# A six-layer kernel on one core: shared expert behind the offsets, first layer begun with its tokens, identity products on TensorE at each layer's front

## The chip, the cores and the metric

One Trainium2 chip; the kernel runs on one of its cores. The metric is device time in microseconds (us), the median over timed executions. One execution was also profiled; every row below is of that one. Engines: PE is TensorE (PEld its weight load), DVE is VectorE, ACT is ScalarE, POOL is GpSimd, SP is the engine that issues most DMAs.

## What is computed

```python
x = L0_attn_X                                       # (8, 256, 128) fp32: 2048 tokens of 128
x = x + 0.5 * _L0_ffn_ref(_layernorm(x), ...)       # layer 1 "glu"
x = x + _L0_attn_ref(_layernorm(x), ...)            # layer 2 "attn"
x = x + 0.5 * _L0_ffn_ref(_layernorm(x), ...)       # layer 3 "glu", same weights as layer 1
x = x + 0.5 * _L1_ffn_ref(_layernorm(x), ...)       # layer 4 "mlp"
x = x + _L1_attn_ref(_layernorm(x), ...)            # layer 5 "rwkv"
x = x + 0.5 * _L1_ffn_ref(_layernorm(x), ...)       # layer 6 "mlp", same weights as layer 4
```

`_L0_ffn_ref` is a mixture of 8 experts, 2 per token, each `((t @ W0 + b0) * silu(t @ W1 + b1)) @ W2 + b2` with 512 hidden columns. `_L1_ffn_ref` has 8 experts of the form `gelu(t @ W1 + b1) @ W2 + b2`, again 2 per token, plus a shared expert `0.5 * gelu(t @ shared_W + shared_b)` for every token, and ends with a norm of its own. The attention layer is causal with a window of 32 keys and 4 sink keys. All is fp32.

## The kernel before

The six layers run one after another over one resident array `x_tok` (128 partitions, 16 groups of tokens, 128 columns). Each engine has one instruction stream in the order written; semaphores carry every dependence between engines.

A feed-forward layer ("moe" in the code, kinds `glu` and `mlp`) has a front and a tile loop. The front, over NBLK = 4 blocks of 512 tokens: DVE takes moments (L281 to L286), POOL the power for the reciprocal deviation (L269), DVE normalises into `xm_tok` (L294), SP stores that to the table `xn_rows` in DRAM (L322). PE transposes the block (`enter`, L453, four transpositions against the identity), ACT copies it out of PSUM (L394), and PE multiplies it with the gate weights (`gates`, L460). The order on PE is `enter(0)`, `enter(1)`, `gates(0)`, `enter(2)`, `gates(1)`, and so on. From the logits (L574 or L577) DVE picks two experts per token and ranks the tokens of each expert by a running count (`incl`, L591). PE turns the last column of `incl` into offsets and totals (L482, L483); DVE makes from these the list of each tile's expert (`te_i`), on which SP waits for the weight loads, and the one-hot pieces (L621 to L625), which PE multiplies into the slot table in four pieces (L489). From the table come the indices (L628, L629) on which POOL gathers the first tiles' rows (L348).

The tile loop runs over NTILE = 39 tiles of 128 slots. PE transposes the gathered rows (L497), multiplies them up (L509 and L512; `mlp` has L512 only) and down (L521) in four chunks, three chunks apart, and transposes back (L528); ACT applies the activation (L422), DVE the gate product (L650) and the copy out (L657), POOL scatters (L355). Weights stand in a ring of five tiles, gathered rows in one of six.

In an `mlp` layer PE multiplies the shared expert for all four blocks (L475 for the bias row, L477 for the four products) after the gate products and ahead of its wait for `incl`. ACT applies its Gelu block by block (L403). PSUM banks 0 to 3 hold it, bank 4 offsets, totals and table, bank 5 the logits, banks 6 and 7 the transpositions.

At the start SP issues the four loads of `x_tok` (L1527), then, in this order, the gate weights of `glu` and of `mlp`, `shared_raw`, `gate_bias`, four more, `attn_raw` (which lies in the space of `y_in`) and last four loads of `shared_row`, an element per descriptor (L1540). All of the small ones count on one semaphore, `small_in`. Ahead of the first layer DVE waits for all eleven and builds the attention masks and some constants (L1602 to L1622); `const_ready` then lets PE begin. In the first layer POOL splits the attention weights into a rounded part and a rest (`attn_weights`, L364 and L367, three times each) between the norm and the gathers.

Of the kernel before, what the change touches and what calls it, by code (L numbers as in the profile page):

```python
# [12 lines left out]
P = 128  # L13
# [5 lines left out]
E = 8  # L19
# [96 lines left out]
def build_program(nc, x_in, glu_pack, glu_gate, glu_gate_b, mlp_pack, mlp_gate, mlp_shared, mlp_rows,  # L116
                  attn_pack, rwkv_pack, rwkv_cols, out, stages=("glu", "attn", "glu", "mlp", "rwkv", "mlp")):
    ctx = ExitStack()
    with ctx:
# [199 lines left out]
        def moe_sp(sp, n, st, m):  # L319
# [6 lines left out]
            if n == 0:  # L326
                zero_values(sp)
# [32 lines left out]
        def attn_weights(pool):  # L360
            pool.wait_ge(sem("attn_in"), 16)
            for c in range(OCOL // 512):
                cols = slice(c * 512, (c + 1) * 512)
                pool.tensor_tensor(ah[:, cols], attn_raw[:, cols], one[:, :].broadcast_to([P, 512]),  # L364
                                   ALU.mult).then_inc(sem("attn_w_ready"), 1)
                pool.wait_ge(sem("attn_w_ready"), 2 * c + 1)
                pool.tensor_tensor(al[:, cols], attn_raw[:, cols], ah[:, cols].bitcast(F32),  # L367
                                   ALU.subtract).then_inc(sem("attn_w_ready"), 1)

        def moe_pool(pool, n, st, m):  # L370
            for b in range(NBLK):
                rstd_pool(pool, st, "_in", b, b % 2)
            if n == 0:
                attn_weights(pool)
# [71 lines left out]
        def moe_pe(pe, n, st, m):  # L446
# [19 lines left out]
            pe.wait_ge(sem("const_ready"), 1)  # L466
            enter(0)
            for b in range(NBLK):
                if b + 1 < NBLK:
                    enter(b + 1)  # L470
                ins = gates(b)
            ins.then_inc(sem(st + "_logits"), 1)
            if not m.gated:
                for b in range(NBLK):
                    nc.tensor.matmul(banks[b][:, :], ones_sq[0:1, :], shared_row[0:1, :], start=True, stop=False)  # L475
                    for t in range(TPB):
                        ins = nc.tensor.matmul(banks[b][:, t * P:(t + 1) * P], xT_sb[:, b, t * P:(t + 1) * P],  # L477
                                               shared_raw[:, 0:D], start=False, stop=t == TPB - 1)
                    ins.then_inc(sem(st + "_shared"), 1)

# [3 lines left out]
                sem(st + "_offs"), 1)  # L484
            for i in range(PIECES):
# [4 lines left out]
            ins.then_inc(sem(st + "_table"), 1)  # L490

# [54 lines left out]

        def moe_dve(v, n, st, m):
# [22 lines left out]
            weights8 = w8[:, :].unsqueeze(2).broadcast_to(wide)  # L570
# [88 lines left out]
            for j in range(NTILE):  # L659
                for c in range(HC):  # L660
                    chunk(j, c)
                    if c == 1 and j >= 2:
                        tile_out(j - 2)
# [1013 lines left out]
```

## Time and profile before

| what | us |
|---|---|
| median of 3 timed runs | 1111.09 |
| lowest and highest of them | 1110.9, 1112.58 |
| the profiled execution | 1110.58 |
| its span, first to last instruction | 1108.8 |
| first layer's first tile transposed | 63.3 |
| third layer's first tile transposed | 452.46 |
| fourth layer's first tile transposed | 645.95 |
| mean granted clock of PE over the span | 0.859 |

The profiled execution is one of many; the span leaves out 1.8 us around the first and last instruction. The granted clock is a share of 2.4 GHz: it is 1.00 or 0.50 (1.2 GHz) at any moment, and a value between the two in a stretch says how much of it went by at either. A fp32 product of 128x128 by 128x128 is two records on PE, a transposition one.

### The profile page before, as it was taken

Reading aid. Unit: us, or ns where it says so; the run is one execution under the profiler, and the core shown is the slowest. Engines: PE = TensorE matmul, PEld = TensorE weight load, DVE = VectorE, ACT = ScalarE, POOL = GpSimd, SP = SyncE. Lnnn points to the kernel's source line nnn. Section 1 sums busy time; section 2 is a strip of 40 time slices with the busy share of each in tenths; the row PEclk is TensorE's granted clock in tenths of the full one; section 3 lists DMA queues with packets and bytes.
Section 4 is the critical chain, followed back from the end, with each engine's and each line's share of the span. In section 5 each row is a group of like instructions: output and inputs, shape, how many; then the busy total and the mean of one; then the engine's idle time right before and its main releaser. Section 6 shows DMA issues by size and latency. Waiting matters only on the chain.

```text
span 1108.8 us, 17251 instructions
## 1 busy us (share of the span) xinstructions
PE 794.3 (72%) x5220; PEld 682.3 (62%) x5220; DVE 539.4 (49%) x1633; ACT 447.2 (40%) x1259; POOL 433.6 (39%) x448
## 2 busy tenths in 40 slices
PE   0589997378989865899983777774187867777750
PEld 0479997267777644799983566664034655677650
DVE  3734444777666537344446521103889643410117
ACT  0035554144444320355550135654087331255640
POOL 1256663012122211466641056663363210466631
PEclk9999999688989995799995579998598985699985
DMA  3559985363513003598954247775000000477752
GB/s 103 124 186 295 290 279 178 102 143 66 124 39 86 2 0 95 188 292 287 277 188 143 64 124 215 212 210 165 1 0 1 1 28 27 142 215 214 212 170 59
DMA packets 79082, 153.77 MB, mean 139 GB/s; under 512 B 11082, under 2 KB 54035, under 8 KB 78992
## 3 DMA queue, kind: packets, MB, share of 16 engines
q1 hardware_dynamic: 69008, 134.03, 40.5%
q0 software_dynamic: 9984, 18.65, 6.1%
q8 instruction: 43, 0.70, 0.3%
q14 instruction: 47, 0.39, 0.1%
HBM read 134.21 MB, written 20.25 MB: 139 GB/s over the span
## 4 chain that ended last, share of the span: by engine, by line
PE 59%; DVE 24%; issue 5%; ACT 4%; DMA 4%; POOL 2%; SPq 1%; POOLq 0%; ACTq 0%; DVEq 0%
PE bank L521 14%; PE bank L512 13%; PE bank L509 8%; PE bank L945 3%; DVE stats L281 2%; PE bank L528 2%; PE bank L460 2%; PE bank L935 2%; DVE oh_b L623 2%; PE bank L497 2%; DVE sh_tok L675 2%; DVE x_tok L675 2%; PE bank L908 2%; PE bank L1270 1%; PE bank L477 1%
## 5 line engine op out<-in xcount | busy, mean ns | idle before, releaser
L512 PE MATMUL bank<-xt,weights 128*128 128x128 f32 x1248 | 250.5, 284 | 34.4 <-ACT xt L411 26.0
L521 PE MATMUL bank<-hid,weights 128*128 128x128 f32 x1248 | 246.4, 280 | 3.4 <-issue 1.9
L348 POOL DMA_INDIRECT xg<-xn_rows,gidx x156 | 153.1, 981 | 234.3 <-DVE gidx L629 129.9
L512 PEld LDWEIGHTS bank<-xt,weights 128*128 128x128 f32 x1248 | 197.4, 199 | 41.1 <-ACT xt L411 31.4
L521 PEld LDWEIGHTS bank<-hid,weights 128*128 128x128 f32 x1248 | 192.1, 195 | 7.0 <-issue 2.9
L355 POOL DMA_INDIRECT y_rows<-yo,sidx x156 | 157.1, 1007 | 90.0 <-issue 54.6
L650 DVE SCALAR_TENSOR_TENSOR hid<-bank,weights,act_ring 128x128 f32<-128x128 f32 x312 | 108.9, 349 | 136.4 <-ACT act_ring L422 89.0
L422 ACT ACTIVATE act_ring<-bank,weights 128x128 f32<-128x128 f32 x312 | 115.8, 371 | 105.9 <-PE bank L512 90.4
L657 DVE COPY yo<-bank 128x128 f32<-128x128 f32 x156 | 44.6, 286 | 209.6 <-remote 122.5
L422 ACT ACTIVATE hid<-bank,weights 128x128 f32<-128x128 f32 x312 | 111.5, 372 | 78.7 <-PE bank L521 47.4
L509 PE MATMUL bank<-xt,weights 128*128 128x128 f32 x624 | 128.7, 289 | 4.8 <-issue 3.0
L269 POOL TENSOR_TENSOR rstd<-var_eps,neghalf 128x4 f32<-128x4 f32 x32 | 34.0, 1062 | 204.7 <-DVE var_eps L286 204.7
L509 PEld LDWEIGHTS bank<-xt,weights 128*128 128x128 f32 x624 | 96.5, 195 | 13.9 <-issue 8.4
L768 POOL TENSOR_TENSOR probs<-probs,rowinv 116x512 f32<-116x512 f32 x36 | 40.4, 1121 | 120.3 <-DVE rowinv L1041 120.3
L411 ACT ACTIVATE xt<-bank 128x128 f32<-128x128 f32 x156 | 42.4, 272 | 85.0 <-PE bank L497 84.4
L430 ACT ACTIVATE yt<-bank,weights 128x128 f32<-128x128 f32 x156 | 57.9, 371 | 12.2 <-PE bank L521 12.1
L453 PE MATMUL bank<-ident,xm_tok 128*128 128x128 f32 x64 | 17.6, 430 | 62.8 <-DVE xm_tok L294 62.8
L497 PE MATMUL bank<-ident,xg 128*128 128x128 f32 x156 | 44.2, 283 | 16.8 <-DMA xg<-xn_rows,gidx 16.8
L528 PE MATMUL bank<-ident,yt 128*128 128x128 f32 x156 | 45.4, 291 | 10.7 <-ACT yt L430 9.2
L453 PEld LDWEIGHTS bank<-ident,xm_tok 128*128 128x128 f32 x64 | 12.2, 228 | 65.0 <-issue 56.1
L489 PE MATMUL bank<-oh_a,oh_b 128*128 128x40 f32 x128 | 30.3, 384 | 26.3 <-DVE oh_a L625 26.3
L489 PEld LDWEIGHTS bank<-oh_a,oh_b 128*128 128x128 f32 x128 | 28.5, 327 | 28.1 <-DVE oh_a L625 28.1
(220 smaller groups left out, 1340.8 us busy)
## 6 DMA issues: line engine op xcount, KB each, us to landing
weights<-glu_pack SPq DMA_DIRECT2D x78, 772.5 KB
weights<-mlp_pack SPq DMA_DIRECT2D x78, 514.5 KB
v_sb<-v_rows SPq DMA_DIRECT2D x48, 180.0 KB, 6.6
y_in<-y_rows SPq DMA_DIRECT2D x32, 256.0 KB, 4.7
xn_rows<-xm_tok SPq DMA_DIRECT2D x16, 256.0 KB, 2.2
v_rows<-vd SPq DMA_DIRECT2D x16, 256.0 KB, 2.8
xg<-xn_rows,gidx POOLq DMA_INDIRECT x156
y_rows<-yo,sidx POOLq DMA_INDIRECT x156
```

What stands on the lines that cost most here:

```text
L348: pool.indirect_dma_start(out=xg[:, slot, :], out_offset=None, in_=xn_dram.ap()[:, :], in_offset=bass.IndirectOffsetOnAxis(ap=gidx[:, j:j ...
L355: pool.indirect_dma_start(out=y_dram.ap()[:, :], out_offset=bass.IndirectOffsetOnAxis(ap=sidx[:, j:j + 1], axis=0), in_=yo[:, j, :], in_of ...
L422: act.activation(dst[:, k % 4, :], banks[k % 4][:, 0:TS], m.func, bias=wt[:, j % WSLOTS, m.bias_act + c:m.bias_act + c + 1]).then_inc(sem( ...
L430: act.activation(yt[:, j % 2, :], YD[j % 2], ACT.Identity, bias=wt[:, j % WSLOTS, m.bias_out:m.bias_out + 1]).then_inc(sem(st + "_ysb"), 1)
L489: ins = nc.tensor.matmul(TABLE, oh_b[:, u, :], oh_a[:, u, :], start=u == 0, stop=u == 2 * NT - 1)
L497: nc.tensor.transpose(XT, xg[:, slot, :], ident[:, :]).then_inc(sem(st + "_gT"), 1)
L509: nc.tensor.matmul(banks[k % 4][:, TS:2 * TS], wt[:, slot, c * P:(c + 1) * P], xt[:, j % 2, :], start=True, stop=True)
L512: nc.tensor.matmul(banks[k % 4][:, 0:TS], wt[:, slot, o:o + P], xt[:, j % 2, :], start=True, stop=True).then_inc(sem(st + "_up"), 1)
L521: nc.tensor.matmul(YD[j % 2], wt[:, j % WSLOTS, o:o + P], hid[:, k % 4, :], start=c == 0, stop=c == HC - 1).then_inc(sem(st + "_dn"), 1)
L528: nc.tensor.transpose(YO, yt[:, j % 2, :], ident[:, :]).then_inc(sem(st + "_yT"), 1)
L650: nc.vector.scalar_tensor_tensor(hid[:, k % 4, :], banks[k % 4][:, TS:2 * TS], wt[:, j % WSLOTS, m.bias_lin + c:m.bias_lin + c + 1], act_r ...
L657: nc.vector.tensor_copy(yo[:, j, :], YO).then_inc(sem(st + "_yo"), 1)
```

## The change

Four things, with the names of the code:

1. In `moe_pe`, the shared expert's four blocks are a function `shared(b)`. Block 0 stays ahead of the wait for `incl`; blocks 1 and 2 go behind the offsets and totals; block 3 goes behind the slot table.
2. The first layer no longer waits for all small loads. `glu_gate` and `gate_bias` get a semaphore of their own (`first_gate_in`), on which PE waits instead of `const_ready`. The masks become a function `masks`, called after the first layer's norms and ahead of its wait for the logits; the constants a function `constants`, called after the slot indices. The loads of `shared_row` move behind the stores of `xn_rows` on SP.
3. PE multiplies the identity by itself (`warm(times)`, into the first 128 columns of bank 4): 24 times ahead of the first layer's `enter(0)`, 8 times ahead of that of the others, twice ahead of each later `enter`, and 8 times after the gate products of a `glu` layer.
4. The split of the attention weights leaves POOL and goes to DVE, one of six instructions after each of the first layer's tiles 8 to 13 (`attn_weight`).

```diff
@@ moe_sp, after the xn_rows stores of the first layer
             if n == 0:
+                for t in range(TPB):
+                    sp.dma_start(shared_row[0:1, t * D:(t + 1) * D], mlp_shared[:, D:D + 1].rearrange("d o -> o d"),
+                                 allow_slow_non_contiguous=True).then_inc(sem("small_in"), 16)
                 zero_values(sp)
@@
-        def attn_weights(pool):
-            pool.wait_ge(sem("attn_in"), 16)
-            for c in range(OCOL // 512):
-                cols = slice(c * 512, (c + 1) * 512)
-                pool.tensor_tensor(ah[:, cols], attn_raw[:, cols], one[:, :].broadcast_to([P, 512]),
-                                   ALU.mult).then_inc(sem("attn_w_ready"), 1)
-                pool.wait_ge(sem("attn_w_ready"), 2 * c + 1)
-                pool.tensor_tensor(al[:, cols], attn_raw[:, cols], ah[:, cols].bitcast(F32),
-                                   ALU.subtract).then_inc(sem("attn_w_ready"), 1)
+        def attn_weight(i):
+
+            c, rest = divmod(i, 2)
+            cols = slice(c * 512, (c + 1) * 512)
+            nc.vector.wait_ge(sem("attn_in"), 16)
+            if rest:
+                nc.vector.wait_ge(sem("attn_w_ready"), i)
+                ins = nc.vector.tensor_tensor(al[:, cols], attn_raw[:, cols], ah[:, cols].bitcast(F32), ALU.subtract)
+            else:
+                ins = nc.vector.tensor_copy(ah[:, cols], attn_raw[:, cols])
+            ins.then_inc(sem("attn_w_ready"), 1)
@@ moe_pool
-            if n == 0:
-                attn_weights(pool)
@@ moe_pe
-            pe.wait_ge(sem("const_ready"), 1)
+            if n:
+                pe.wait_ge(sem("const_ready"), 1)
+            else:
+                pe.wait_ge(sem("first_gate_in"), 32)
+            def warm(times):
+
+                for _ in range(times):
+                    nc.tensor.matmul(banks[4][:, 0:P], ident[:, :], ident[:, :], start=True, stop=True)
+
+            warm(8 if n else 24)
             enter(0)
             for b in range(NBLK):
                 if b + 1 < NBLK:
+                    warm(2)
                     enter(b + 1)
                 ins = gates(b)
+            if m.gated:
+                warm(8)
             ins.then_inc(sem(st + "_logits"), 1)
+            def shared(b):
+                nc.tensor.matmul(banks[b][:, :], ones_sq[0:1, :], shared_row[0:1, :], start=True, stop=False)
+                for t in range(TPB):
+                    ins = nc.tensor.matmul(banks[b][:, t * P:(t + 1) * P], xT_sb[:, b, t * P:(t + 1) * P],
+                                           shared_raw[:, 0:D], start=False, stop=t == TPB - 1)
+                ins.then_inc(sem(st + "_shared"), 1)
+
             if not m.gated:
-                for b in range(NBLK):
...
+                shared(0)
             pe.wait_ge(sem(st + "_incl"), st.at("_incl", 1))
             nc.tensor.matmul(OFFS, tri[:, :], incl[:, :, NT - 1], start=True, stop=True)
             nc.tensor.matmul(TOTS, ones_sq[:, :], incl[:, :, NT - 1], start=True, stop=True).then_inc(
                 sem(st + "_offs"), 1)
+            if not m.gated:
+                shared(1)
+                shared(2)
             for i in range(PIECES):
...
             ins.then_inc(sem(st + "_table"), 1)
+            if not m.gated:
+                shared(3)
@@ masks(v) and constants(v): the instructions that stood ahead of the layers, unchanged; their waits
+            v.wait_ge(sem("tables_set"), 8)
+            v.wait_ge(sem("ident_set"), 1)
...
+            v.wait_ge(sem("small_in"), 16 * 9)
@@ moe_dve, ahead of the wait for the logits
+            if n == 0:
+                masks(v)
@@ moe_dve, after the indices and the tokens' weights
+            if n == 0:
+                constants(v)
@@ moe_dve, at the end of tile j
+                if n == 0 and 8 <= j < 8 + 2 * OCOL // 512:
+                    attn_weight(j - 8)
@@ SP's loads at the start
-            sp.dma_start(gate_raw["glu"][:, :], glu_gate).then_inc(sem("small_in"), 16)
+            sp.dma_start(gate_raw["glu"][:, :], glu_gate).then_inc(sem("first_gate_in"), 16)
+            sp.dma_start(gate_bias[:, :], glu_gate_b.broadcast_to([P, E])).then_inc(sem("first_gate_in"), 16)
...
-            for t in range(TPB):
-                sp.dma_start(shared_row[0:1, t * D:(t + 1) * D], mlp_shared[:, D:D + 1].rearrange("d o -> o d"),
-                             allow_slow_non_contiguous=True).then_inc(sem("small_in"), 16)
```

## Rows read from the trace of the kernel before

**Rows 1.** Timeline, first front: start us, us, engine, line, operation, xcount [idle before <- releaser].

```profile
16.45 0.23 DVE L1602 CAST ident_r<-ident 128x128 fp32r<-128x128 f32 x1 [14.97 <-DMA shared_row<-mlp_shared]
...
20.76 0.87 DVE L281 BATCH_NORM_STATS2 stats<-x_tok 128x6 f32<-128x128 f32 x4
...
28.38 5.98 DVE L294 TENSOR_SCALAR xm_tok<-x_tok,meanvar,rstd 128x128 f32<-128x128 f32 x8
...
35.31 3.42 PE L460 MATMUL bank<-glu_gate_raw,xT_sb 128*128 128x8 f32 x16
```

**Rows 2.** DMA issues: ns and starts of the token loads, their landing, and the bias's.

```profile
L1527 SPq DMA_DIRECT2D x_tok<-x_in x4: 461/500/507, 0.8 to 2.4; - x4
...
DMA to landing us min/median/max: 2.9/3.7/4.6
...
gate_bias<-glu_gate_b SPq DMA_DIRECT2D x1, 4.0 KB, 3.5
```

**Rows 3.** Timeline, front of the third layer (`glu`).

```profile
411.96 0.69 DVE L1046 TENSOR_TENSOR x_tok<-x_tok,bank 128x512 f32<-128x512 f32 x1 [15.43 <-PE bank L950]
...
416.60 1.09 PE L453 MATMUL bank<-ident,xm_tok 128*128 128x128 f32 x4 [4.68 <-DVE xm_tok L294]
...
420.17 2.36 DVE L294 TENSOR_SCALAR xm_tok<-x_tok,meanvar,rstd 128x128 f32<-128x128 f32 x8
...
424.74 3.42 PE L460 MATMUL bank<-glu_gate_raw,xT_sb 128*128 128x8 f32 x16
...
433.30 0.59 PE L482 MATMUL bank<-incl,tri 128*128 128x8 f32 x2 [5.13 <-DVE incl L591]
...
440.39 1.90 PE L489 MATMUL bank<-oh_a,oh_b 128*128 128x40 f32 x8 [6.08 <-DVE oh_a L625]
...
448.51 0.20 DVE L628 TENSOR_SCALAR sidx<-bank 128x40 uint32<-128x40 f32 x1 [1.99 <-PE bank L489]
...
452.46 0.47 PE L497 MATMUL bank<-ident,xg 128*128 128x128 f32 x1 [3.98 <-DMA xg<-xn_rows,gidx]
```

**Rows 4.** Timeline, front of the fourth layer (`mlp`).

```profile
607.50 3.42 PE L460 MATMUL bank<-mlp_gate_raw,xT_sb 128*128 128x8 f32 x16
...
610.85 2.07 PE L475 MATMUL bank<-shared_row,ones_sq 1*128 1x512 f32 x2
...
614.86 2.07 PE L475 MATMUL bank<-shared_row,ones_sq 1*128 1x512 f32 x2
...
627.64 0.17 DVE L598 TENSOR_SCALAR over<-bank 128x8 int32<-128x8 f32 x1 [11.32 <-PE bank L483]
...
641.80 0.20 DVE L628 TENSOR_SCALAR sidx<-bank 128x40 uint32<-128x40 f32 x1 [1.99 <-PE bank L489]
...
645.95 0.47 PE L497 MATMUL bank<-ident,xg 128*128 128x128 f32 x1 [4.18 <-DMA xg<-xn_rows,gidx]
```

**Rows 5.** Windows of 5 us: busy of PE, PEld, DVE, ACT, POOL, granted clock, DMA share, GB/s.

```profile
410.00:415.00 5.00, 1.23 (x6) 0.42 (x4) 2.94 (x16) 0.60 (x1) 0.88 (x1) 0.88 0.00 0
455.00:460.00 5.00, 5.00 (x33) 5.00 (x33) 1.42 (x5) 1.64 (x5) 3.64 (x4) 0.68 0.22 52
615.00:620.00 5.00, 5.00 (x12) 2.63 (x12) 1.22 (x4) 1.70 (x3) 0.00 (x0) 0.50 0.00 0
650.00:655.00 5.00, 4.99 (x33) 4.80 (x32) 0.20 (x1) 2.44 (x7) 3.77 (x4) 0.73 0.32 60
```

**Rows 6.** Timeline of PE, first tiles of the first layer.

```profile
67.07 0.64 PE L509 MATMUL bank<-xt,weights 128*128 128x128 f32 x2
67.50 0.63 PE L512 MATMUL bank<-xt,weights 128*128 128x128 f32 x2
```

**Rows 7.** Windows of the first and the fourth layer's tile loop, columns as in rows 5.

```profile
66.00:190.00 124.00, 120.43 (x1006) 115.53 (x1005) 59.97 (x195) 67.71 (x232) 72.25 (x74) 1.00 0.80 255
648.00:764.00 116.00, 90.94 (x698) 82.72 (x696) 14.02 (x50) 69.64 (x232) 73.24 (x74) 0.98 0.69 195
```

**Rows 8.** Timeline, a VectorE instruction of 128x512 in the fourth layer.

```profile
642.75 0.68 DVE L640 TENSOR_TENSOR x_tok<-x_tok,half_beta 128x512 f32<-128x512 f32 x1
```

More of the change, by code:

```diff
@@ L544, in moe_pe, with masks, constants @@
             tile_out(NTILE - 1)
+        def masks(v):
+            v.wait_ge(sem("tables_set"), 8)
+            v.wait_ge(sem("ident_set"), 1)
+            nc.vector.tensor_copy(ident_r[:, :], ident[:, :])
+            for r in range(1, 4):
+                link(nc.vector.tensor_scalar(row_at[:, 1:2], row_at[:, 0:1], float(QW), float(-QW),
+                                             ALU.is_ge, ALU.mult))
+                link(nc.vector.tensor_tensor(row_at[:, 0:1], row_at[:, 0:1], row_at[:, 1:2], ALU.add))
+            nc.vector.tensor_scalar(seen[:, 0, :], key_at[:, :], row_at[:, 0:1], None, ALU.is_ge)
+            link(nc.vector.tensor_scalar_add(row_at[:, 1:2], row_at[:, 0:1], float(LEFT)))
+            link(nc.vector.tensor_scalar(seen[:, 1, :], key_at[:, :], row_at[:, 1:2], None, ALU.is_le))
+            link(nc.vector.tensor_tensor(seen[:, 2, :], seen[:, 0, :], seen[:, 1, :], ALU.mult))
+            for q in range(2):
+                link(nc.vector.tensor_scalar(seen[:, q, :], key_at[:, :], float(SINK + LEFT - QW * q), None, ALU.is_ge))
+                link(nc.vector.tensor_tensor(seen[:, q, :], seen[:, q, :], seen[:, 2, :], ALU.mult))
+            nc.vector.memset(seen[:, 1:3, 0:SINK], 1.0)
+            link(nc.vector.tensor_scalar_add(row_at[:, 1:2], row_at[:, 0:1], -float(SINK)))
+            link(nc.vector.tensor_scalar(seen[:, 0, 0:SINK], key_at[:, 0:SINK], row_at[:, 1:2], None, ALU.is_le))
+            nc.vector.tensor_scalar(mask[:, :, :], seen[:, :, :], -1.0, -HIDDEN, ALU.add, ALU.mult).then_inc(
+                sem("mask_ready"), 1)
+        def constants(v):
+            v.wait_ge(sem("small_in"), 16 * 9)
+            nc.vector.tensor_scalar(one_minus[:, :], mix_cols[:, C_RK:C_RK + 5], -1.0, 1.0, ALU.mult, ALU.add)
+            nc.vector.tensor_scalar_mul(half_u[:, :], mix_cols[:, C_U:C_U + 1], 0.5)
+            nc.vector.tensor_scalar_mul(half_gamma[:, :], half_gamma[:, :], 0.5)
+            nc.vector.tensor_scalar_mul(half_beta[:, :], half_beta[:, :], 0.5).then_inc(sem("const_ready"), 1)
+            v.wait_ge(sem("const_ready"), 1)
         def moe_dve(v, n, st, m):
@@ L1529, in _ @@
                     sem("x_loaded"), 16)
-            sp.dma_start(gate_raw["glu"][:, :], glu_gate).then_inc(sem("small_in"), 16)
+            sp.dma_start(gate_raw["glu"][:, :], glu_gate).then_inc(sem("first_gate_in"), 16)
+            sp.dma_start(gate_bias[:, :], glu_gate_b.broadcast_to([P, E])).then_inc(sem("first_gate_in"), 16)
             sp.dma_start(gate_raw["mlp"][:, :], mlp_gate).then_inc(sem("small_in"), 16)
             sp.dma_start(shared_raw[:, :], mlp_shared).then_inc(sem("small_in"), 16)
-            sp.dma_start(gate_bias[:, :], glu_gate_b.broadcast_to([P, E])).then_inc(sem("small_in"), 16)
             sp.dma_start(half_gamma[:, :], mlp_rows[0:1, :].broadcast_to([P, D])).then_inc(sem("small_in"), 16)
@@ L1577, in _ @@
                       allow_small_or_imprecise_dtypes=True).then_inc(sem("tables_set"), 1)
-            if stages[0] not in ("glu", "mlp"):
-                attn_weights(pool)
             for n, (st, kind) in enumerate(order):
```

30 lines of the change are left out of this document (removed).

## The prediction

> **What bounds the kernel now.** I read the chain of work that ended last first, then the timeline of each stretch ahead of a feed-forward layer's first tile (its front), then the granted clock there. The six layers run one after another, and a front is a serial passage: norm, gate logits, ranking on VectorE, slot table, first gather. What a front loses, the end loses. Three things are to be seen.
>
> In the first layer, VectorE does nothing until 16.45 us, 14.97 us of it waiting for the four tiny `shared_row` loads that are issued last; then come masks and constants, and its norm begins at 20.76 [rows 1]. The tokens have long been there: their last issue starts at 2.4 and lands at most 4.6 later, so at 7.0 [rows 2]. Two blocks of the norm's products take 5.98 us while GpSimd splits the attention weights, against 2.36 in the third layer, where it doesn't [rows 1, 3].
>
> In the two `mlp` layers TensorE runs the shared expert as soon as the logits are out, four blocks of 4.01 us (610.85 to 614.86 is one). The offsets sit behind it: VectorE waits 11.32 us for them [rows 4]. From the end of the logits (call it L) to the first tile's transposition is 645.95 - 610.92 = 35.0 us; the `glu` layer needs 452.46 - 428.16 = 24.3 [rows 3, 4]. The last layer repeats the pattern.
>
> In every front TensorE runs at 1.2 GHz: the granted clock falls in 410 to 415, ahead of the third layer's, and is 0.50 from 615 to 620 though TensorE is busy all the time [rows 5]. It rises only in the tile loop: 0.68 in 455 to 460 and 0.73 in 650 to 655 put the rises at 458.2 and 652.7, which is 4.9 and 5.9 us after the first expert products (0.85 us behind the first transposition). In the first front the column says 1.00 because nothing has changed yet; two products 0.43 us apart at 67 us show that it is 1.2 GHz there too [rows 6]. At 2.4 GHz the loop's 1006 records in 120.43 us give 0.12 each, 0.24 per product of two records [rows 7].
>
> **The change, part by part.** *First front.* VectorE's waits for the small loads leave the entry; masks come behind the norms, constants behind the slot indices. So the norm starts at 7.0. From the third layer its length is 412.65 to 422.53, some 9.9 us [rows 3], so it ends at 17; masks (with the constants 16.45 to 20.76, at most 4.3 us) end at 21.3 [rows 1]. TensorE starts once both gate loads are in: `gate_bias` takes the sixth place, issued at 3.5, landing 3.5 later: 7.0 too [rows 2]. It then multiplies the identity 24 times. At 0.43 that is 10.3 us, to 17.3. The first transpositions could have begun about 11 (4 us after the norm's start, as 412.6 to 416.6 [rows 3]), so these products are on the path. If the clock rises 4.9 to 5.9 us in, as in the loops, 11.5 to 13.8 products are done by then and the rest take 0.24: end at 14.9 to 15.3; I take 15.1. Behind it: 16 transpositions (4 in 0.85 us, less the tail of the row's 1.09), 6 identity products of 0.43 and 32 gate records of 0.214 (3.42 for 16 [rows 3]) make 3.4 + 2.6 + 6.8 = 12.8 us at 1.2 GHz, with the last result's 0.2 13.0; at 2.4 GHz 6.6. Held at 2.4, L is 21.7. The third layer shows that the clock falls again when only light work is left: TensorE stopped 4.68 us ahead of 416.60, at 411.9 [rows 3], and 0.88 in 410 to 415 is a fall at 413.8 [rows 5]. If it falls here with half the passage done, that is 3.3 + 6.4 us: L at 24.8. I take 23.0. Before, L was 35.31 + 3.42 = 38.73 [rows 1]. Term: **-15.7**; bounds -17.0 and, with no rise at all (L = 30.3), -8.4. GpSimd's splitting no longer collides with the norm; that is inside these numbers, since the norm is counted at its undisturbed length. Masks end before L, so they are covered; with L earlier than 21.3 they would cost the difference. The four `shared_row` loads and the zeroing of `v_rows` go behind the `xn_rows` stores on SP (at 17 plus 3 us of issue, landing some 7 us later); the next on SP, the weights, wait for the expert list, 8 us after L, and the constants need `shared_row` only 20 us after L. Constants stand before VectorE's first tile work, which is 5 us away. No cost.
>
> *Other three fronts.* The 8 products ahead need 3.4 us at 0.43 and lie in TensorE's wait of 412.65 to 416.60 for the norm; free, 0.5 us short of costing. Of the three pairs between blocks, the first lies in the wait for the second block's norm (9.9 us for four blocks is 2.4 to 2.5 each, and a block's transpositions take 0.85); from the second transposition on TensorE is full to L, so two pairs are on the path: 2 x 0.86 = 1.7 us at 1.2 GHz. In the `glu` layers 8 more stand in the wait for the ranking (428.16 to 433.30, 5.1 us): free. Does the clock rise? Eight products are 3.4 us of heavy work, while the loops needed 4.9 and 5.9; what follows is light, and 615 to 620 shows full but mixed work at 0.50 throughout. I take no rise: **+1.7 each, +5.1**; bounds: -2.8 each were all of it at 2.4 GHz (the norm's end 422.53 then sets L: last transpositions, copy and gates, about 2.8 us behind it, 425.3 instead of 428.16).
>
> *Shared expert.* With one block (4.0 us) ahead, TensorE is back before the ranking ends at L + 5.1. The offsets then leave at L + 6.0, as in the `glu` layer. Blocks two and three take until L + 14.0. The one-hot pieces are ready from L + 12.2 (440.39) at 2.07 each, and TensorE needs 1.71 for 8 records of 0.214. Begun late, they end at 14.0 + 4 x 1.71 + 0.2 = L + 21.1 instead of L + 20.35 (448.51 [rows 3]): 0.75 late. Block four follows, L + 20.9 to 24.9. The first gather returns 645.95 - 641.80 = 4.15 after the indices, L + 25.25, so block four is hidden, and its Gelu runs beside the transposition; what it would cost uncovered is 4.0. From 35.0 to 25.25: **-9.75 per layer, -19.5**. Bounds: at 2.4 GHz another -0.75 each; with block four on the path +4.0 each.
>
> *Attention weights on VectorE.* Three copies and three subtractions of 128x512, in tiles 8 to 13 of the first loop. The nearest row of that size takes 0.68 [rows 8]: at most 4.1 us of VectorE. It is busy 59.97 of 124 us there [rows 7], and a chunk has two others between it and its use. Between 0 and +4.1 I take **+0.3**. The Trainium skill (SBUF — State Buffer, "SBUF: two separate sides") speaks against it: such a VectorE copy shuts GpSimd out of writing the descriptors of its gathers. By that rule an estimate of up to 3 x 0.68 = 2.0 us of gather delay would be added, if the gathers were not six tiles ahead. No row here shows it with a copy.
>
> **Sum.** -15.7 + 5.1 - 19.5 + 0.3 = -29.8. The profiled execution took 1110.58 (span 1108.8), 0.5 below the median of 1111.09; taken off the median, 1081.3 us. Its own range, with L from 21.7 to 24.8, the fronts from +1 (clock up for part of the passage) to +1.7 and the weights from 0 to 4.1, is 1078 to 1087.
>
> **Rivals.**
> (a) The identity leaves the clock alone. For it: no row has such products back to back, and 16 us of shared expert left it at 0.50. Against: expert products of the same shape raise it. Then L is 30.3: 1081.3 + 7.3 = 1088.6.
> (b) The identity keeps 2.4 GHz through all fronts, as the added pairs might. First front 21.7 (-1.3), three fronts at -2.8 instead of +1.7 (-13.5), pieces not late (-1.5): 1065. Against: 3.4 us is less than either rise took. The Trainium skill (TensorE: Matmul & The Clock Gate, "What's actually happening") says that activity releases a throttle that is the default; by that rule, with the pairs as enough activity, it would be this 1065. The 0.50 of 615 to 620 bears it out only for heavier work.
> (c) The shared expert's wait only moves: pieces and first tile wait for blocks two to four as the offsets did. Then the 19.5 us stay: 1100.8. Against: the rows put 24.9 before 25.25.
> (d) Slower: the `mlp` loop's clock. A tile there has 18 records, 3.8 us at 1.2 GHz, against about 3.0 a tile now (116 us [rows 7] for some 39). If the new phase let the clock drop in these loops, each tile at 1.2 costs 0.8; the gain of 29.8 is gone after 37 of the 78. Against: granted 0.98 over 648 to 764 now.
>
> **How the numbers follow.** The forecast gets 0.60, (a) 0.20, (b) 0.12, (c) 0.05, (d) 0.03. The range takes in the forecast's own and (a), 1068 to 1092, and leaves out (b), (c) and (d), 2 in 10. A change of 0.2% (2.2 us) is about what can be told from none: only (d) ends at or above it. Faster 0.95, same 0.02, slower 0.03.
>
> **What would show it.** First norm statistics at 7; the identity's records falling from 0.213 to 0.11 apart within the first 24; first logits about 23. VectorE's wait for the offsets under 1 us in the `mlp` layers and 25.3 us from L to the first transposition. Granted clock 0.50 and 1.7 us more in the other fronts. Wrong, if the identity's rate never changes, if the later fronts show 1.00, or if block four ends after the gather lands.

## The result, and the profile after

| | median us | lowest to highest | runs |
|---|---|---|---|
| before | 1111.3 | 1108.79 to 1112.58 | 8 |
| changed | 1072.3 | 1069.65 to 1076.1 | 8 |

The ratio is 0.9655, with a 95% interval of 0.9635 to 0.9674: 39 us less, where the forecast was 29.8 less (1081.3, range 1068 to 1092). The profiled execution of the changed kernel took 1073.26, its span is 1071.5; before it was 1108.8. The terms below are of these two spans.

Timeline of the changed kernel: first front, then the passage of the third layer, the front of the fourth and the passage of the sixth (start us, us, engine, line, operation, xcount, idle before and its releaser). L456 is `enter`, L463 the gate products, L476 the identity, L508 the slot table, L518 the first tile.

```profile
7.09 0.87 DVE L281 BATCH_NORM_STATS2 stats<-x_tok 128x6 f32<-128x128 f32 x4 [5.61 <-DMA x_tok<-x_in]
7.53 8.29 PE L476 MATMUL bank<-ident 128*128 128x128 f32 x48 [7.53 <-DMA gate_bias<-glu_gate_b]
...
14.70 2.36 DVE L294 TENSOR_SCALAR xm_tok<-x_tok,meanvar,rstd 128x128 f32<-128x128 f32 x8
15.66 0.60 PE L456 MATMUL bank<-ident,xm_tok 128*128 128x128 f32 x4
...
20.60 1.91 PE L463 MATMUL bank<-glu_gate_raw,xT_sb 128*128 128x8 f32 x16
...
22.54 0.29 DVE L627 TENSOR_TENSOR logits<-bank,gate_bias 128x128 f32<-128x128 f32 x1 [1.71 <-PE bank L463]
...
47.05 0.48 PE L518 MATMUL bank<-ident,xg 128*128 128x128 f32 x1 [4.22 <-DMA xg<-xn_rows,gidx]
...
401.66 0.66 PE L456 MATMUL bank<-ident,xm_tok 128*128 128x128 f32 x4 [1.75 <-DVE xm_tok L294]
...
404.56 0.96 PE L463 MATMUL bank<-glu_gate_raw,xT_sb 128*128 128x8 f32 x8
...
405.38 0.90 PE L476 MATMUL bank<-ident 128*128 128x128 f32 x4
406.49 1.12 PE L456 MATMUL bank<-ident,xm_tok 128*128 128x128 f32 x4 [0.21 <-DVE xm_tok L294]
...
410.81 3.42 PE L463 MATMUL bank<-glu_gate_raw,xT_sb 128*128 128x8 f32 x16
...
603.99 0.17 DVE L651 TENSOR_SCALAR over<-bank 128x8 int32<-128x8 f32 x1 [0.79 <-PE bank L499]
...
611.62 6.99 PE L508 MATMUL bank<-oh_a,oh_b 128*128 128x40 f32 x32
...
618.65 0.20 DVE L681 TENSOR_SCALAR sidx<-bank 128x40 uint32<-128x40 f32 x1 [2.49 <-PE bank L508]
...
622.87 0.48 PE L518 MATMUL bank<-ident,xg 128*128 128x128 f32 x1 [0.25 <-DMA xg<-xn_rows,gidx]
...
883.59 0.66 PE L456 MATMUL bank<-ident,xm_tok 128*128 128x128 f32 x4 [0.35 <-DVE xm_tok L294]
...
890.68 1.91 PE L463 MATMUL bank<-mlp_gate_raw,xT_sb 128*128 128x8 f32 x16
```

Windows of the changed kernel (busy of PE, PEld, DVE, ACT, POOL, granted clock, DMA share, GB/s).

```profile
400.00:405.00 5.00, 2.03 (x17) 1.84 (x17) 4.86 (x29) 0.83 (x2) 2.35 (x3) 1.00 0.18 54
405.00:410.00 5.00, 4.79 (x26) 4.50 (x26) 2.51 (x13) 0.96 (x2) 1.03 (x1) 0.57 0.52 156
410.00:415.00 5.00, 5.00 (x25) 5.00 (x24) 0.66 (x3) 0.60 (x1) 0.00 (x0) 0.50 0.01 3
...
585.00:590.00 5.00, 3.96 (x25) 3.38 (x24) 4.86 (x27) 1.19 (x2) 2.24 (x3) 0.84 0.35 105
...
885.00:890.00 5.00, 3.58 (x30) 3.39 (x31) 4.40 (x21) 1.19 (x2) 2.07 (x2) 1.00 0.39 117
...
624.00:740.00 116.00, 92.91 (x701) 85.53 (x701) 14.79 (x52) 69.81 (x233) 73.78 (x74) 0.96 0.69 195
```

Read it against before. The norm begins at 7.09 instead of 20.76, and its last two blocks take 2.36 us again instead of 5.98 [rows 1]. The wait for the offsets in the `mlp` layer is 0.79 instead of 11.32 [rows 4]. The gate products of the third layer take 3.42 for 16, as before [rows 3], but those of the sixth take 1.91: the clock was 2.4 GHz there (1.00 in 885 to 890), and 1.2 in the third from 405.7 on (0.57, then 0.50).

Call the time from a front's first transposition to its logits the passage; L is the end of the logits. "Loop and end" of layer 1 runs from its first tile to the last sum into `x_tok`; layer 5 from the last sum of layer 4 to the first transposition of layer 6. Each time below is read from the timeline; the lines add up to the difference of the spans.

| us | before | changed | difference | forecast |
|---|---|---|---|---|
| start to first tile, first layer | 63.30 | 47.05 | -16.25 | -15.7 |
| passages, layers 3, 4, 6 | 11.56 each | 12.57, 12.58, 9.00 | -0.5 | +5.1 |
| L to first tile, layers 4, 6 | 35.03, 35.24 | 25.07, 25.15 | -20.05 | -19.5 |
| loop and end of layer 1 | 141.08 | 142.69 | +1.6 | +0.3 |
| layer 5 (not changed) | 119.94 | 118.33 | -1.6 | 0 |
| all the rest | | | -0.5 | 0 |
| span | 1108.8 | 1071.5 | -37.3 | -29.8 |

Of the 7.5 us between forecast and span 5.6 lie in the passages of the later fronts. The -1.6 of layer 5, which no edit touched, is scatter: measured from the end of the fourth layer's loop, the stretch takes 145.55 before and 143.93 changed, but 145.15 and 147.76 in two of the kernels below (shared expert alone, first front alone).

### The profile page after: what moved, and what is told of

The parts are those of the page before. It is cut to its first block, busy times and chain, and to the rows that moved or that the text cites. A ratio compares the mean times of both kernels' runs of the same rounds, so it can differ in the third digit from the quotient of the medians.

```text
span 1071.5 us, 17606 instructions
## 1 busy us (share of the span) xinstructions
PE 808.5 (75%) x5396; PEld 698.0 (65%) x5396; DVE 538.4 (50%) x1639; ACT 448.5 (42%) x1259; POOL 427.1 (40%) x442
## 4 chain that ended last, share of the span: by engine, by line
PE 53%; DVE 23%; issue 8%; another core or an unknown queue 6%; DMA 4%; ACT 3%; POOL 3%; SPq 1%; POOLq 0%; ACTq 0%; DVEq 0%
PE bank L542 11%; PE bank L533 11%; PE bank L530 7%; PE bank L1003 3%; DVE stats L281 2%; PE bank L993 2%; DVE sh_tok L733 2%; DMA y_in<-y_rows 2%; PE bank L508 2%; PE bank L966 2%; PE bank L1328 1%; PE bank L549 1%; PE bank L463 1%; PE bank L518 1%
## 5 line engine op out<-in xcount | busy, mean ns | idle before, releaser
L433 ACT ACTIVATE yt<-bank,weights 128x128 f32<-128x128 f32 x156 | 58.0, 372 | 14.4 <-PE bank L542 14.2
L476 PE MATMUL bank<-ident 128*128 128x128 f32 x176 | 32.8, 352 | 26.3 <-DVE x_tok L733 16.5
L518 PE MATMUL bank<-ident,xg 128*128 128x128 f32 x156 | 44.4, 285 | 8.8 <-DMA xg<-xn_rows,gidx 8.8
L476 PEld LDWEIGHTS bank<-ident 128*128 128x128 f32 x176 | 29.7, 258 | 26.9 <-DVE x_tok L733 16.7
L993 PE MATMUL bank<-probsT,v_sb 128*128 128x116 f32 x288 | 41.0, 289 | 0.7 <-ACT y_sb L886 0.7
L1333 PE MATMUL bank<-ident,xn_tok 128*128 128x128 f32 x32 | 6.2, 327 | 46.6 <-DVE xn_tok L1458 36.7
```

Source lines behind the costliest of these rows:

```text
L433: act.activation(yt[:, j % 2, :], YD[j % 2], ACT.Identity, bias=wt[:, j % WSLOTS, m.bias_out:m.bias_out + 1]).then_inc(sem(st + "_ysb"), 1)
L476: nc.tensor.matmul(banks[4][:, 0:P], ident[:, :], ident[:, :], start=True, stop=True)
L518: nc.tensor.transpose(XT, xg[:, slot, :], ident[:, :]).then_inc(sem(st + "_gT"), 1)
L993: ins = nc.tensor.matmul(banks[4][:, g * ROWS:(g + 1) * ROWS], v_sb[:, i % 2, s, q, p2, :], probsT[:, u % 2, g * ROWS:(g + 1) * ROWS], sta ...
```

## The experiments

There were twelve runs in three groups, each group on one chip with the kernel before beside it (its median there: 1110.69, 1114.63, 1110.87). On the second chip the tile loops are longer, by 0.5 to 1.9 us in the kernel without identity, so its times are compared with each other alone.

| group | kernel | median us | lowest to highest | ratio, 95% interval |
|---|---|---|---|---|
| 1 | changed | 1071.23 | 1069.9 to 1072.27 | 0.9645 [0.9623, 0.9667] |
| 1 | no identity | 1076.11 | 1073.66 to 1076.9 | 0.9691 [0.9668, 0.9713] |
| 1 | shared expert alone | 1088.48 | 1087.57 to 1089.48 | 0.9801 [0.9779, 0.9823] |
| 1 | first front alone | 1096.34 | 1095.91 to 1097.15 | 0.9876 [0.9853, 0.9898] |
| 2 | no identity | 1083.04 | 1078.85 to 1083.99 | 0.9701 [0.9675, 0.9727] |
| 2 | identity in the first front only | 1083.8 | 1079.15 to 1084.88 | 0.9711 [0.9686, 0.9736] |
| 2 | identity in the later fronts only | 1078.93 | 1076.4 to 1088.27 | 0.9692 [0.9658, 0.9726] |
| 2 | all waits filled | 1075.42 | 1072.89 to 1078.17 | 0.9635 [0.961, 0.9659] |
| 3 | changed | 1072.77 | 1070.62 to 1073.85 | 0.9649 [0.9627, 0.9671] |
| 3 | identity ahead of its waits | 1062.74 | 1060.09 to 1064.22 | 0.9563 [0.9539, 0.9586] |
| 3 | early identity only | 1074.67 | 1074.02 to 1076.82 | 0.9681 [0.9659, 0.9703] |
| 3 | attention weights on GpSimd | 1080.13 | 1073.54 to 1084.1 | 0.9722 [0.9694, 0.975] |

**The changed kernel again**, twice, with no edit.

> The changed kernel once more, for a second sample of the granted clock at the fronts. In its first profile the passage from the first transposition to the logits took 12.57 us (third layer), 12.58 (fourth) and 9.00 (sixth), where before it was 11.56 in each. Theory A: these three depend on where the clock happens to rise and fall, so in a new execution they are dealt anew, each between 9.0 and 12.6, and the time moves by up to 3 x 3.6 = 11 us between executions: 1069 to 1077 again. Rival B: they are fixed by the program, the third and fourth at 12.6 and the sixth at 9.0 again.

> The changed kernel once more, as reference for the others on the same chip and as another sample of its later fronts. Theory A (each later front takes 12.57 us from first transposition to logits if its clock stays at 1.2 GHz, and 9.00 if it rose in time, and which one it is differs from execution to execution): none to three fronts of 9.00 in the profile, no value between them, and the time 3.6 us lower for each; ratio 0.9645 to 0.9655. Rival: the fronts are fixed by the program, and 9.00 comes at the last layer again as in the first profile of it.

Passages in layers 3, 4, 6: 12.58, 9.01, 12.57 in the first of these profiles, 12.57, 12.20, 12.58 in the second, 12.57, 12.58, 9.00 in the profile with the result. So the front whose clock stays up is not fixed by the program. Two values are not quite all there is: at 12.20 the clock fell a little later than at 12.57.

**Without the identity.** Run in groups 1 and 2.

```diff
-            def warm(times):
-
-                for _ in range(times):
-                    nc.tensor.matmul(banks[4][:, 0:P], ident[:, :], ident[:, :], start=True, stop=True)
-
-            warm(8 if n else 24)
...
-                    warm(2)
...
-            if m.gated:
-                warm(8)
```

> The changed kernel without any identity product. Theory A: the identity products as a whole are worth nothing. In the first front the transpositions can then begin at about 11 instead of 15.66, and the 11.56 us of the old passage at 1.2 GHz end at 22.5, as the 22.51 with them; the other three fronts go back to 11.56 each, +0.5 us in sum against the profiled 12.57, 12.58 and 9.00. So 1072.3 + 0.5 = 1073, within 3 us, and less scatter. Rival B: the higher clock is what shortens the first front; without it the logits come at 28 to 30 there, and the time is 1079 or more.

> The kernel without identity products once more, since its median of 1076.1 lay 4.9 us above the changed kernel's though its profiled execution (1073.7, its fastest) showed the same first front (logits at 22.48) and 11.56 us in the other three. Theory A (worth nothing): this time the median is 1071 to 1074. Rival B (worth some 4 us, mostly by passages of 9.0 instead of 11.56 where the clock happens to be up): 1075 to 1077 again, and the passages are 11.56 three times again.

Timeline of its first front (group 1).

```profile
6.87 0.87 DVE L281 BATCH_NORM_STATS2 stats<-x_tok 128x6 f32<-128x128 f32 x4 [5.40 <-DMA x_tok<-x_in]
...
10.91 1.09 PE L456 MATMUL bank<-ident,xm_tok 128*128 128x128 f32 x4 [10.91 <-DVE xm_tok L294]
...
19.06 3.42 PE L463 MATMUL bank<-glu_gate_raw,xT_sb 128*128 128x8 f32 x16
...
22.52 0.29 DVE L618 TENSOR_TENSOR logits<-bank,gate_bias 128x128 f32<-128x128 f32 x1 [1.89 <-PE bank L463]
```

TensorE begins to transpose at 10.91 instead of 15.66 and is slower then (3.42 for 16 gate products instead of 1.91): the logits arrive at 22.52, with the identity at 22.54. What the 24 products take ahead of the passage, 4.75 us, they give back in it (6.85 instead of 11.57). Counted from the norm's first row, since the loads land a little earlier or later, L comes after 15.61 us here and after 15.42 in the changed kernel; in the three other profiles with these products it comes after 15.22, 14.45 and 14.90. So they are worth 0.2 to 1.2 us in the first front. All three later passages are 11.56. That it is worth so little holds for the first front alone: by time the identity as a whole is worth 4.9 us on this chip (1076.11 - 1071.23); the two spans, 1071.8 and 1070.5, account for 1.3 of it.

**The shared expert's move alone**, on the kernel before: `shared(b)` as in the change, nothing else.

```diff
             if not m.gated:
-                for b in range(NBLK):
...
+                shared(0)
...
+            if not m.gated:
+                shared(1)
+                shared(2)
...
+            if not m.gated:
+                shared(3)
```

> The kernel before with the shared expert's blocks moved behind the offsets and the table, nothing else. Theory A: each mlp layer gains what the changed kernel's did from the logits to the first transposition, 35.0 to 25.1, so 2 x 10.0 = 20 us: 1091.3. Rival B: a good part of that gain came with the identity products (less late pieces, a higher clock), so it is under 16 us: above 1095.

Timeline of its fourth layer.

```profile
616.62 0.17 DVE L604 TENSOR_SCALAR over<-bank 128x8 int32<-128x8 f32 x1 [0.79 <-PE bank L484]
...
631.28 0.20 DVE L634 TENSOR_SCALAR sidx<-bank 128x40 uint32<-128x40 f32 x1 [2.48 <-PE bank L493]
...
635.44 0.48 PE L503 MATMUL bank<-ident,xg 128*128 128x128 f32 x1 [0.19 <-DMA xg<-xn_rows,gidx]
```

From L to the first tile are 25.02 and 25.13 us in its two `mlp` layers, as in the changed kernel, without an identity product: 22.2 us by time, 20.1 by the timeline. The last row shows how close block four comes: TensorE was idle 0.19 us before the gathered rows landed.

**The first front alone**: the change without identity products and with the shared expert as before.

```diff
-            warm(8 if n else 24)
...
-                shared(0)
+                for b in range(NBLK):
+                    nc.tensor.matmul(banks[b][:, :], ones_sq[0:1, :], shared_row[0:1, :], start=True, stop=False)
...
-                shared(1)
-                shared(2)
...
-                shared(3)
```

> The kernel before with the first layer begun with its tokens and the attention weights split on VectorE; no identity product, the shared expert as before. Theory A: logits of the first layer at 22.5 instead of 38.73, of which the layer's end gives back 1.6 us as in the changed kernel: 14.6 us, 1096.7. Rival B: at 1.2 GHz throughout, the early start is worth 8 to 9 us only: 1102 to 1103.

L is 22.55, the first tile 47.11, and the time 14.4 us less than before (1110.69 - 1096.34). The first loop takes 125.09 with the split of the attention weights in it, against 125.05 before. L to the first tile in the `mlp` layers stays at 35.07 and 35.08. This and the shared expert alone make 14.4 + 22.2 = 36.6, of the 39.5 of the whole change on this chip.

**The identity in the first front only, and in the later ones only.**

```diff
-                for _ in range(times):
+                for _ in range(0 if n else times):
```

```diff
-                for _ in range(times):
+                for _ in range(times if n else 0):
```

> The changed kernel with identity products in the first front only. Theory A: the 24 products give back in the passage what they take ahead of it, logits at 22 to 22.5 as without them; so the time is that of the kernel without identity products within 1 us. Rival B: they keep the clock up beyond the logits (in the changed kernel to 26.9) and gain 1 us or more by it in the ranking or the first tiles.

> The changed kernel with identity products in the later three fronts only. Theory A: whatever the identity products are worth is here: each front is 12.57 without and 9.0 with a raised clock, so the time is that of the changed kernel, 1071 to 1073, by luck of the fronts. Rival B: the worth is in the first front, and this kernel is as slow as the one without, 1075 to 1077.

The first: L at 21.60 with a start at 14.74, later passages 11.55 to 11.56, and the same time as without any (1083.8 and 1083.04). The second: L at 22.42, passages 12.58, 9.00, 9.01, and 4.1 us less in the medians, though the ratios' intervals overlap. The three passages add up to 4.1 us less as well (30.59 against 34.67). So on this chip, as far as one profile of each tells, what the identity gives comes from the later fronts in which the clock is up.

**All waits filled.** The identity ahead of the waits instead of behind them (26 products before the wait for the first gate loads; 78 or 17 behind a layer's last product and ahead of the wait for its tokens), and more of it between logits, offsets, pieces and first tile.

```diff
+            if n == 0:
+                warm(26)
+                pe.wait_ge(sem("first_gate_in"), 32)
+            else:
+                kind = order[n - 1][1]
+                warm({"attn": 17, "glu": 78, "rwkv": 17, "mlp": 78}[kind])
+                pe.wait_ge(x_done(n - 1), x_at(n - 1, NBLK))
+                pe.wait_ge(sem("const_ready"), 1)
...
-                    warm(2)
+                    warm((6, 4, 0)[b])
...
+                warm(10, 7)
...
+            warm(24 if m.gated else 6, 7)
...
+                if i:
+                    warm(4, 7)
...
+            warm(14 if m.gated else 5, 7)
```

> The changed kernel with identity products in every wait of TensorE in a feed-forward front: 26 ahead of the first gate loads (they start with the identity, at about 1.6), 78 at the end of a glu tile loop and 17 after attention and rwkv, ahead of the wait for the tokens; 6, 4, 0 between blocks; 20 or 10 in the ranking; 24 or 6 ahead of the pieces, 4 between pieces, 14 or 5 ahead of the first tile. Theory A (the clock is what the fronts lack, and it stays up only where TensorE has no long light stretch): logits of the first front at 20, all three later passages 9.0, the table 0.9 us earlier in four fronts, tile loops begun at 2.4 GHz (2.4 us each in the glu layers, about 1 in the mlp ones): some 20 us under the changed kernel, 1052. Rival B: the clock falls somewhere all the same, the products then take 0.43 each and stand in the way: 78 of them 33 us instead of 17, and the time is 1080 or more.

Timeline of its first front.

```profile
1.59 7.52 PE L470 MATMUL bank<-ident 128*128 128x128 f32 x52 [1.59 <-POOL ident L1617]
...
17.45 1.91 PE L463 MATMUL bank<-glu_gate_raw,xT_sb 128*128 128x8 f32 x16
...
20.56 0.28 DVE L633 TENSOR_TENSOR logits<-bank,gate_bias 128x128 f32<-128x128 f32 x1
...
35.35 2.05 PE L470 MATMUL bank<-ident 128*128 128x128 f32 x8
37.05 1.88 PE L513 MATMUL bank<-oh_a,oh_b 128*128 128x40 f32 x8
...
42.17 5.01 PE L470 MATMUL bank<-ident 128*128 128x128 f32 x28
```

L is 19.36, and the later passages 8.43, 9.29, 8.43: the clock was up from the first transposition on in three fronts, and rose within the passage of the fourth layer. But at 35.4 us and again in the sixth layer it fell in the middle of the pieces, while TensorE was busy nearly all the time; the filling then took twice as long (8 records 2.05 us) and stood before the pieces. From L to the first tile it took 27.65 and 28.10 there, some 3 us more than the 24.54 and 25.15 of the changed kernel. In the first front 1.2 of that is not the clock: VectorE was still at the masks and came to the logits only at 20.56. Against the kernel without identity on this chip L came 2.8 us earlier and the later passages took 8.5 less; of these 11.3 us 2.8 are left by the two profiled spans (1077.0 and 1074.2), 7.6 by the medians (1083.04 - 1075.42). The loops did not gain from starting at 2.4 GHz: 127.61 and 129.31 in the `glu` layers, 126.65 and 127.83 without identity on the same chip.

**Only ahead of its waits.** The same without what stands behind the logits (and 86 products for 78).

```diff
+            if n == 0:
+                warm(26)
+                pe.wait_ge(sem("first_gate_in"), 32)
+            else:
+                kind = order[n - 1][1]
+                warm({"attn": 17, "glu": 86, "rwkv": 17, "mlp": 86}[kind])
+                pe.wait_ge(x_done(n - 1), x_at(n - 1, NBLK))
...
-            warm(8 if n else 24)
...
-                    warm(2)
+                    warm((6, 4, 0)[b])
...
-            if m.gated:
-                warm(8)
```

> The changed kernel, with the identity only where TensorE waits anyway: 26 products before the first layer's wait for its gate loads (from about 1.6 us on), 86 or 17 behind the work of the layer before and ahead of the wait for its tokens, 6, 4 and 0 between the blocks, none behind the logits. Theory A: started ahead of its waits, TensorE is at 2.4 GHz when the first transposition comes and keeps it until the logits: first logits at 19.4 as in the kernel with all waits filled (19.36), first tile 24.4 behind them as in the changed kernel, passages from first transposition to logits 8.4 to 9.3 in all three later fronts, against 12.57 (clock at 1.2) or 9.00 in the changed one. That is 3.1 + 2 to 3 x 3.9 less: some 8 to 12 us under the changed kernel on this chip, a ratio of 0.954 to 0.958. Rival B: what the passages gain is given back behind them, as the first and last front of the kernel with all waits filled lost 3.2 and 3.0 us between logits and first tile and its third layer's loop took 129.31 against 127.85; then 0 to 6 us, 0.960 to 0.9645.

Timeline of its first front and of the third layer's passage, then windows in the fronts of layers 3, 4 and 6.

```profile
11.11 0.63 PE L456 MATMUL bank<-ident,xm_tok 128*128 128x128 f32 x4 [0.58 <-DVE xm_tok L294]
...
17.63 1.91 PE L463 MATMUL bank<-glu_gate_raw,xT_sb 128*128 128x8 f32 x16
...
20.56 0.26 DVE L586 TENSOR_SCALAR mask<-seen 128x192 fp32r<-128x192 f32 x1
20.73 0.28 DVE L626 TENSOR_TENSOR logits<-bank,gate_bias 128x128 f32<-128x128 f32 x1
...
45.10 0.47 PE L517 MATMUL bank<-ident,xg 128*128 128x128 f32 x1 [4.11 <-DMA xg<-xn_rows,gidx]
...
399.93 0.63 PE L456 MATMUL bank<-ident,xm_tok 128*128 128x128 f32 x4 [0.88 <-DVE xm_tok L294]
...
406.45 1.91 PE L463 MATMUL bank<-glu_gate_raw,xT_sb 128*128 128x8 f32 x16
```

```profile
400.00:405.00 5.00, 4.64 (x39) 4.29 (x40) 4.74 (x26) 1.19 (x2) 2.06 (x2) 1.00 0.35 105
...
580.00:585.00 5.00, 4.64 (x41) 4.29 (x40) 4.77 (x26) 1.43 (x3) 2.06 (x2) 1.00 0.37 113
...
875.00:880.00 5.00, 4.64 (x41) 4.29 (x40) 4.74 (x27) 1.35 (x3) 2.07 (x2) 1.00 0.35 105
```

All three later passages are 8.43 at a granted clock of 1.00, and the time is 10.0 us under the changed kernel beside it: the fastest version, 48 us under the kernel before. The passages give 3.77 to 4.14 each, 12.05 in all. One number of the expectation missed: L is 19.54, but the first tile comes 25.56 behind it, not 24.4. VectorE ends the masks only at 20.7, 1.2 us after L, so in the first layer they are no longer covered. Two things changed at once here, the place ahead of the waits and the number between the blocks; the next run parts them for the first front, and no run does for the later ones.

**Early identity only**: 26 products ahead of the first wait for the gate loads, none elsewhere.

```diff
+                for _ in range(26):
+                    nc.tensor.matmul(banks[4][:, 0:P], ident[:, :], ident[:, :], start=True, stop=True)
                 pe.wait_ge(sem("first_gate_in"), 32)
...
-            warm(8 if n else 24)
...
-                    warm(2)
...
-            if m.gated:
-                warm(8)
```

> The changed kernel with 26 identity products ahead of the first wait for the gate loads and none anywhere else. Theory A: begun at 1.6 us they cost nothing and the clock is up at the first transposition; the first logits come at 19.4 to 20.5 instead of the 22.1 to 22.5 of the kernel without identity, the later passages stay at 11.56; 2 to 3 us under the kernel without identity, so a ratio near 0.967. Rival: without the pairs between the blocks the clock falls again in the passage; logits at 22 or later, nothing gained, 0.969 to 0.970.

Windows of its first front.

```profile
8.00:9.00 1.00, 1.00 (x11) 1.00 (x10) 0.97 (x8) 0.00 (x0) 1.00 (x1) 1.00 0.93 229
...
10.00:15.00 5.00, 2.85 (x15) 2.64 (x16) 4.86 (x28) 1.19 (x2) 2.24 (x3) 0.71 0.67 236
15.00:20.00 5.00, 5.00 (x26) 5.00 (x26) 4.33 (x24) 1.19 (x2) 0.23 (x1) 0.50 0.41 110
```

The rival holds. The clock is up before the passage and falls in it, between 12 and 13 us; the passage takes 11.55, L is 22.01. Raising the clock is not enough: with 6 and 4 products between the blocks (the run above) it stayed up, and with pairs it stayed up in the changed kernel's first front, but not in its third layer. Its time is 1.9 us above the changed kernel's.

**The attention weights back on GpSimd**, between the first layer's norm and its gathers.

```diff
+        def attn_weights(pool):
+            pool.wait_ge(sem("attn_in"), 16)
...
+            if n == 0:
+                attn_weights(pool)
...
-                if n == 0 and 8 <= j < 8 + 2 * OCOL // 512:
-                    attn_weight(j - 8)
```

> The changed kernel with the split of the attention weights back on GpSimd between the first layer's norm and its gathers. Theory A: GpSimd's splitting and VectorE's norm hinder each other, as two blocks' products took 5.98 us against 2.36 in the kernel before; the first logits come up to 3.6 us later than the 22.1 to 22.5 of the changed kernel, 24 to 26, the loop stays at 125 to 127, and the time is 2 to 3.6 us above the changed kernel. Rival: the split on VectorE costs the first loop what it saves in the front (up to the 4.1 us of its six instructions); then the time is equal, or lower by up to 2 us, and the loop shorter.

Timeline of its first front.

```profile
14.62 5.99 DVE L294 TENSOR_SCALAR xm_tok<-x_tok,meanvar,rstd 128x128 f32<-128x128 f32 x8
...
21.61 1.27 POOL L370 TENSOR_TENSOR attn_lo<-y_in,attn_hi 128x512 fp32r<-128x512 f32 x1
21.71 1.18 DVE L576 TENSOR_TENSOR row_at<-row_at 128x1 f32<-128x1 f32 x1
...
26.19 0.28 DVE L627 TENSOR_TENSOR logits<-bank,gate_bias 128x128 f32<-128x128 f32 x1
...
50.57 0.48 PE L518 MATMUL bank<-ident,xg 128*128 128x128 f32 x1 [4.12 <-DMA xg<-xn_rows,gidx]
```

The collision is back, and it reaches the masks: an instruction of 128x1, elsewhere 0.16 us, takes 1.18 while GpSimd splits. L is only 0.56 later than in the changed kernel (23.07 for 22.51), but VectorE comes to the logits at 26.19, and the first tile is 3.5 late (50.57 for 47.05; against the changed kernel on this chip, 45.38, it is 5.2). The Trainium skill (SBUF — State Buffer, "SBUF: two separate sides") says that VectorE and GpSimd have one pair of ports in common, which one of them holds for a whole instruction; these rows agree. By time it is 7.4 us (1080.13 - 1072.77); the profiled execution was its fastest, 1073.54, with two later passages of 9.0, and what lengthened the runs of 1079 to 1084 was not seen.

## Why the prediction was right, and where not

**First front: right in size, but the worth of the identity was not costed.** Forecast -15.7, measured -16.25. Norm at 7.09 (7.0), identity until 15.7 (15.1), L at 22.51 (23.0), masks covered. The clock rose within the 24 products, as taken; that it "falls here with half the passage done" did not happen, since it was still up at 22.5. But the prediction costed the identity only against itself at 1.2 GHz (L at 30.3) and never against leaving it out. Its own rows had that sum: transpositions from 11 on and a passage of 11.56 make 22.6. Nearly the whole term comes from the earlier entry, as the kernel without identity shows; the 24 products add 0.2 to 1.2 us.

**Later fronts: the step that failed.** "I take no rise: +1.7 each, +5.1." The step compared 3.4 us of identity with the 4.9 and 5.9 us of the loops, as if the clock always began at 1.2 GHz and light work always lost it. In the changed kernel the third layer's passage began at 1.00, as the clock had been before the fall in [rows 5], and lost it at 405.7; the fourth gained it within (0.84 in 585 to 590) and lost it again; the sixth gained it just ahead and kept it. Where it is lost, the pairs cost 1.0, not 1.7, since only the last is on the path: the one ahead of the third block lies in the wait for its norm (0.21 us of idle time were left behind it). It fits there because the first block's gate products still ran at 2.4 GHz (8 records in 0.96 us, against 1.72 before); no later front with pairs stayed at 1.2 GHz from start to end, so the 1.7 itself was not tested. Where it is kept, the passage is 2.56 shorter, close to the -2.8 of the bound. One of three kept it: +1.01 + 1.02 - 2.56 = -0.53 instead of +5.1. How many keep it is dealt anew in each execution; in the last profile of the same kernel none did, and the three passages cost +2.7.

**The range.** The measured 1072.3 lies below the 1078 to 1087 that the prediction's own terms give. It lies in the stated range only because that reaches down to 1068, for which the prediction names no term; that it holds is in part luck.

**Shared expert: right.** Forecast 25.25 from L to the first tile, measured 25.07 and 25.15; indices from L + 21.1, measured 618.65 - 597.80 = 20.85; wait for the offsets 0.79. Its margin of 0.35 us for block four was 0.25.

**Attention weights: right, as far as the scatter lets one see.** The three subtractions take 0.68 each and the copies 0.42 to 0.46.

```profile
L370 DVE TENSOR_TENSOR attn_lo<-y_in,attn_hi 128x512 fp32r<-128x512 f32 x3 | 2.0, 681 | 0.0
L372 DVE CAST attn_hi<-y_in 128x512 fp32r<-128x512 f32 x3 | 1.3, 445 | 0.0
```

First loops with them take 124.81 to 125.17 without identity, with the first front alone and with early identity only, and 125.01 to 126.69 in the changed kernel. With the split on GpSimd they take 125.05 before, 126.13 with the shared expert alone and 125.01 in the last experiment. So no cost shows, to within about 1 us; the gather delay estimated from the Trainium skill (SBUF — State Buffer, "SBUF: two separate sides") is not to be seen with six gathers ahead. The +1.6 of the result's table is no more than this stretch varies by: 141.9 to 143.0 in the changed kernel, and 142.68 with the shared expert alone, whose first layer is that of the kernel before (141.08).

**The rivals.** (a) fell: 48 records took 8.29 us, not 10.3. (b) came in one front of three, which puts the result between the forecast and its 1065; with the identity ahead of its waits and more of it between the blocks it came in all, at 1062.7. (c) and (d) fell: 25 us from L to the first tile, and `mlp` loops of 116.8 and 116.2 against 117.0 and 116.1 before. What the prediction named as a sign that it is wrong, 1.00 in a later front, is what the sixth layer shows.

**Open.** The identity is worth 4.9 us in one comparison and 1.9 in another (early identity only, which loses it again), more than the 1.3 by which two profiled spans differ. If the passages of 12.57 and 9.00 fall by chance in each run, a part of this is chance; the rest lies in executions that were not profiled.

## What to carry to other kernels

Work that serves no immediate consumer goes behind the step that others wait for: that alone gave 20 of the 37 us here, and it held to 0.35 us a layer because both ends of the cover were counted. Products that only raise the clock belong ahead of the wait, not behind it, with enough of them between the light steps to hold it. Ahead alone they were worth nothing in the first front; behind the wait they gave back in the passage about what they took; more of them between the steps, but behind the wait, was not tried. Cost such an addition against leaving it out, and look again at what covered other work once the path is shorter, as the masks here.

## What the runs showed of the hardware

The same program had a front at 1.2 or 2.4 GHz in different executions (passages of 12.57 and 9.00 us, in the fourth or sixth layer or neither). The Trainium skill (TensorE: Matmul & The Clock Gate, "What's actually happening") says that the chip's look at the activity isn't tied to the kernel's start, so that the moment of a change varies by run; the three profiles of the changed kernel agree. The clock can fall while TensorE is busy: at 35.4 us with all waits filled, 8 identity records went from 1.14 to 2.05 us, and TensorE was busy for 0.99 and 1.00 of the two microseconds from 34 to 36. And a VectorE instruction of 128x1 takes 1.18 us instead of 0.16 beside a GpSimd instruction of 128x512.
